# One table less to turn: the relative-position table of a decoder kernel, read already reversed

## Chip, cores and metric

The kernel runs on one core of a Trainium2 chip. The metric is the device time of one execution in microseconds (us). Three runs of the kernel before took 2072.72, 2078.66 and 2079.03 us; the median is 2078.66.

## What is computed

The reference is a decoder of four layers on 8 sequences of 256 tokens with 128 features, all float32. Each layer is `x = x + attn(norm(x))`, then a cross attention with a context, then an FFN. The change touches the self-attention of the second layer (L1), which adds a bias to its scores that depends on the distance of two tokens alone:

```python
pos = jnp.arange(n)                                   # n = 256
bucket = _relative_position_bucket(pos[None, :] - pos[:, None])   # 32 buckets
bias = jnp.transpose(rel_emb[bucket], (2, 0, 1))      # 16 heads, 256 queries, 256 keys
dots = jnp.einsum('bhid,bhjd->bhij', q, k) * 64 ** -0.5 + bias[None]
attn = jax.nn.softmax(dots, axis=-1)
```

For one head the bias has 511 different values, one for each distance from -255 to 255: a vector `vec[h]` with `bias[h, i, j] = vec[h][j - i + 255]`.

## The kernel before, in words

The eight sequences are dealt to two streams, four each. Every engine has a program of its own, and in it each stream walks through the twelve blocks of the decoder (L0_attn, L0_xattn, L0_ffn, L1_attn, ...), one sequence ("item") after another. The order in which an engine takes steps of the two streams is written out by hand, as strings of digits (`TURNS`): a step ends at a `yield`, and a digit says how many steps to take of one walk. An engine executes its instructions strictly in that order and waits at semaphores. Stream 0 is some items ahead of stream 1: when it begins L1_attn, stream 1 still has items of L0_ffn to do.

An item of L0_ffn (lines 984 to 1013) is a chain: transposes of the normalized x on TensorE, their copy to SBUF on ScalarE, a first product into two banks, a ReLU on ScalarE, a second product, a ReLU, a third product, which VectorE adds to x.

The table of the bias lies in SBUF as `rel`, 128 partitions by 16 heads by 384 floats, so that query block t reads columns `128 - 128 * t` and the next 255 of its row. It is made in four steps:

- Early in L0_attn a product makes `vec` of all heads (16 partitions), ScalarE copies it to `rel_vec`, and SyncE writes it to DRAM (`rel_vec_d`, 16 rows of 512 floats; line 2778). ScalarE waits for the end of this write before it begins L0_xattn (line 1633), since its place in SBUF is used again.
- In L0_ffn, when both streams are through with L0_xattn (the table's room in SBUF holds other things until then), SyncE reads it back with one DMA (line 2804): partition p takes for each head 384 floats from position p. Row p of the table should begin at position 127 - p; as it is read, the rows stand in the opposite order.
- At stream 0's first item of L1_attn, TensorE turns the rows around with twelve products of 512 columns with a reversed identity matrix (`flip`), into banks S0 and S1 of stream 0 in turn (lines 1087 to 1100), and ScalarE copies each result back over the table (lines 1653 to 1657). Each product waits for the copy of the one before the last.
- VectorE waits for the last copy (line 2134) and then adds the table to the scores and takes the row maxima, head by head (lines 2106 to 2114). Both streams use the table, for all eight items.

Behind the table's DMA, SyncE's program has eight large DMAs that fill two DRAM buffers of each stream with empty rows for the token sort of later layers (lines 2805 to 2812), and then the loads for the fronts of the next cross attention (line 2731).

The helpers that issue all products (`mm`, line 746), all ScalarE activations (`act`, line 1509) and all of SyncE's DMAs (`dma`, line 2684) carry one line each in the profile.

Of the kernel before, what the change touches and what calls it, by code (L numbers as in the profile page):

```python
# [8 lines left out]
F32 = mybir.dt.float32  # L9
# [7 lines left out]
B, S, D = 8, 256, 128  # L17
TOK = S // 128
H, DH = 16, 8
# [171 lines left out]
def positions_reversed():  # L191

    pos = np.arange(S, dtype=np.float32)[:, None]
    theta = pos / np.float32(10000.0) ** (np.arange(0, D, 2, dtype=np.float32) / np.float32(D))
    pe = np.stack([np.sin(theta), np.cos(theta)], axis=-1).reshape(S, D)
    return np.ascontiguousarray(pe[::-1].T.astype(np.float32))
# [45 lines left out]
def layout(v):  # L242
# [37 lines left out]
        ("L0x_v", v["L0_xattn_Wkv"][D:].T), ("L0x_o", v["L0_xattn_Wo"].T),  # L280
        ("L1x_q", by_parity(v["L1_xattn_w_q"])), ("L1x_k", by_parity(v["L1_xattn_w_k"])),
        ("L1x_p", by_parity(v["L1_xattn_w_p"])), ("L1x_v", v["L1_xattn_w_v"]), ("L1x_o", v["L1_xattn_w_o"]),
        ("pe_rev", positions_reversed()), ("flip", np.eye(128, dtype=np.float32)[::-1])]
    packs["L1a"] = [("L1a_q", v["L1_attn_Wq"]), ("L1a_k", v["L1_attn_Wkv"][:, :1024]),
                    ("L1a_v", v["L1_attn_Wkv"][:, 1024:]), ("L1a_o", tiles(v["L1_attn_Wo"]))]
    packs["rel"] = [("rel_emb", v["L1_attn_rel_emb"]), ("buckets", bucket_table())]
# [233 lines left out]
def program(nc, dram, where, out):  # L520
# [60 lines left out]
    W2 = {n: cols(region2, "L1a", n) for (p, n) in where if p == "L1a"}  # L581
    L1f = {n: cols(region2, "L1f", n) for (p, n) in where if p == "L1f"}
    rel = region2[:, width("L1a"):width("L1a") + rel_w].rearrange("p (h c) -> p h c", h=H)
    rel_flat = rel.rearrange("p h c -> p (h c)")
    ident = P["ident"]
    at_sort = width("L1a") + rel_w - width("sort")
    SORT = {n: cols(region2, "sort", n, at_sort) for (p, n) in where if p == "sort"}
# [8 lines left out]
    rel_in = streams[0].OTp[0:32, :, :].rearrange("p a c -> p (a c)")[:, 0:width("rel")]  # L596
    rel_emb, rel_buckets = (rel_in[:, where[("rel", n)][0]:where[("rel", n)][0] + where[("rel", n)][1]] for n in ("rel_emb", "buckets"))
    rel_vec = streams[1].OTp[0:H, :, :].rearrange("p a c -> p (a c)")[:, 0:2 * S - 1]
    rel_vec_d = nc.dram_tensor("rel_vec", (H, 2 * S), F32).ap()

    early_rooms = region1[:, at_rest:at_rest + 8 * TOK * S]
    bands_f = early_rooms[:, 0:3 * TOK * S]
# [139 lines left out]
    def tensor_program(e):  # L742
# [272 lines left out]
        def L1_attn(s, b, j):  # L1015
# [70 lines left out]
            values_ready, turned, OT_of = {}, {}, {}  # L1086
            if b == 0:
                yield
                p.wait_ge(rel_back_sem, 16)
                p.wait_ge(load_sem["early"], 16)  # L1090
                for k in range(rel_w // 512):
                    if k < 2:
                        yield
                        p.clear(s, "S%d" % k)
                    else:
                        yield
                        p.wait_ge(scalar_tables, PLACE + k - 1)
                    mm(s.bank[k % 2], W1["flip"], rel_flat[:, k * 512:(k + 1) * 512]).then_inc(first_full, 1)
                yield
                p.wait_ge(scalar_tables, PLACE + rel_w // 512)  # L1100
            p.next(s.exps, H)
            yield from norm(s, j)
            yield
# [401 lines left out]
    def scalar_program(e):  # L1505
# [145 lines left out]
        def L1_attn(s, b, j):  # L1651
            dw, quarter = 64, 4
            if b == 0:
                for k in range(rel_w // 512):
                    yield
                    a.wait_ge(first_full, PLACE_FULL + k + 1)
                    act(rel_flat[:, k * 512:(k + 1) * 512], s.bank[k % 2]).then_inc(scalar_tables, 1)
            yield from norm(s)

            def q_of_quarter(qu):  # L1660
                yield
                a.wait_ge(s.to_scalar, a.next(s.to_scalar))
                act(flat2(q_rooms[s.n][qu % 2]), s.S0, scale=dw ** -0.5).then_inc(s.qa_out, 1)

            def exps(n):
                Pq = s.P[:, n // 2 % 2, n % 2, :, :]
                yield
                a.wait_ge(s.heads_out, a.next(s.heads_out))
                for t in range(TOK):
                    i = act(Pq[:, t, :], Pq[:, t, :], ACT.Exp, bias=s.negm[:, t, n:n + 1], scale=-1.0, accum_out=s.sums[:, t, n:n + 1])  # L1670
                i.then_inc(s.exps, 1)
            yield from q_of_quarter(0)
            yield from from_T(s, flat2(s.v_rooms[0]), s.T)
            for g in range(10):
                if g < 8:
                    yield from exps(2 * g)
                    yield from exps(2 * g + 1)
                if 1 <= g <= 8:
                    yield from from_T(s, flat2(s.turned_P[1]), s.T)
                if g % 2:  # L1680
                    if g < 7:
                        yield from q_of_quarter((g + 1) // 2)
                    if g >= 3:
                        yield
                        a.wait_ge(s.weighed, a.next(s.weighed))
                        act(flat2(s.OT[:, :, :]), s.V).then_inc(s.OT_ready, 1)
                elif 2 <= g < 8:
                    yield from from_T(s, flat2(s.v_rooms[g // 2 % 2]), s.S1)
            yield
# [141 lines left out]
    def vector_program(e):  # L1831
# [264 lines left out]
        def L1_attn(s, b, j):  # L2096
            dw, quarter = 64, 4
            v.next(s.qa_out, 4)

            def k_of_quarter(qu):  # L2100
                yield
                v.wait_ge(s.to_vector, v.next(s.to_vector))
                v.e.tensor_copy(flat2(k_rooms[s.n][qu % 2]), s.S1).then_inc(s.kk_out, 1)
                v.next(s.kk_out)

            def add_and_max(g):
                yield
                v.wait_ge(s.to_vector, v.next(s.to_vector))
                for par in range(2):
                    h, Pq = 2 * g + par, s.P[:, g % 2, par, :, :]  # L2110
                    for t in range(TOK):
                        m = v.e.tensor_tensor_reduce(Pq[:, t, :], s.bank[par][:, t * S:(t + 1) * S], rel[:, h, 128 - 128 * t:128 - 128 * t + S],  # L2112
                                                     -1.0, 3.0e38, ALU.add, ALU.min, s.negm[:, t, h:h + 1])
                    m.then_inc(s.heads_out, 1)

            def scale(g):
                pair = slice(2 * g, 2 * g + 2)
                yield
                v.wait_ge(s.exps, v.next(s.exps, 2))
                step(v.e.reciprocal(s.rec[:, :, pair], s.sums[:, :, pair]))  # L2120
                for par in range(2):
                    for t in range(TOK):
                        room = s.P[:, g % 2, par, t, :]
                        i = ts(room, room, s.rec[:, t, 2 * g + par:2 * g + par + 1], None, ALU.mult)
                    i.then_inc(s.scaled, 1)

            def add_quarter(qu):
                if qu:
                    yield
                    v.wait_ge(s.x_part, v.now(s.x_part))  # L2130
                yield from add_x(s, b, s.x_done if qu == 3 else s.x_part)
            yield from k_of_quarter(0)
            yield
            v.wait_ge(scalar_tables, PLACE + rel_w // 512)
            for g in range(10):
                if g < 8:
                    yield from add_and_max(g)
                if 1 <= g <= 8:
                    yield
                    v.wait_ge(s.to_vector, v.next(s.to_vector))  # L2140
                    v.e.tensor_copy(flat2(s.turned_P[0]), s.T).then_inc(s.turned, 1)
                if g % 2:
                    if g < 7:
                        yield from k_of_quarter((g + 1) // 2)
                elif g >= 4:
                    yield from add_quarter(g // 2 - 2)
                if g < 8:
                    yield from scale(g)
            yield from add_quarter(3)
            yield  # L2150
# [529 lines left out]
    def sync_program(e):  # L2680
# [93 lines left out]
        def L0_attn(s, b, j):  # L2774
            if (s.n, j) == (0, 1):
                yield
                d.wait_ge(scalar_tables, REL_VEC)
                dma(rel_vec_d[:, 0:2 * S - 1], rel_vec, rel_out_sem)
            if (s.n, j) == (0, 2):
                for z in streams:  # L2780
                    yield
                    zero_rows(z)
            if (s.n, j) == (0, 3):
                yield
                d.wait_ge(tables, PLACE_CUT)
                d.wait_ge(consts_sem, PLACE_ZERO)
                half = HALF * PAIRS * S
                for par in range(2):
                    dma(streams[1].via[2, half * par:half * (par + 1)].rearrange("(c p s) -> p c s", c=COMBOS, s=S),
                        place_cut[64 * par:64 * (par + 1)], place_sem)  # L2790
                yield
                d.wait_ge(place_sem, 32)
                for par in range(2):
                    dma(phz[HALF * par:HALF * (par + 1), par].rearrange("p i s -> p (i s)"),
                        streams[1].via[2, half * par:half * (par + 1)].rearrange("(r m) -> r m", m=PAIRS * S), place_sem)
            yield

        def L0_ffn(s, b, j):
            if (s.n, j) == (1, 2 * ITEMS):
                yield  # L2800
                d.wait_ge(rel_out_sem, 16)
                for z in streams:
                    d.wait_ge(z.x_done, j)
                dma(rel, bass.AP(tensor=rel_vec_d.tensor, offset=0, ap=[[1, 128], [2 * S, H], [1, S + 128]]), rel_back_sem)
                for z in streams:
                    d.wait_ge(z.behind_zero, 1)
                for z in streams:
# [196 lines left out]
```

## Time and profile before

| | |
|---|---|
| time of the three runs, median | 2078.66 us |
| profiled execution, its own time | 2087.96 us |
| span from first to last instruction | 2086.2 us |
| mean granted TensorE clock | 0.921 of full speed |
| TensorE (PE) busy | 1720.5 us, 82% |
| VectorE (DVE) busy | 1455.4 us, 70% |
| ScalarE (ACT) busy | 1035.3 us, 50% |
| GpSimd (POOL) busy | 461.5 us, 22% |
| DMA queue of SyncE | 215.71 MB, 36.1% of 16 engines |

The page has the busy time of each engine, the same in 40 slices of the span, the DMA queues, the chain of work that ended last (at each step what released it), and the costliest groups of instructions. In that chain 47% of the span lie on TensorE, 26% on VectorE, 9% on DMA. A time in the timeline is counted from the span's start. The length of a matmul is modelled to its end in the pipeline, so lengths of neighbours overlap: the distance of two starts is the time that an instruction holds the engine.

### The profile page before, as it was taken

What the parts mean: (1) busy time and instruction counts of PE and PEld (TensorE: products, weight loads), DVE (VectorE), ACT (ScalarE), POOL (GpSimd) and SP (SyncE); (2) the same over time, 40 slices, a digit from 0 to 9 for tenths busy, and PEclk for the clock granted to TensorE, in tenths of its full rate; (3) what the DMA queues carried; (4) which work ended last, traced back from release to release, by engine and by line L of the source; (5) the groups of instructions that cost most, each with busy time, mean ns of one, the idle gap of its engine ahead of it and who ended that gap; (6) DMA issues with size and microseconds to landing.
All of it is one profiled execution on the core that took longest, in us unless ns stands there. A gap on an engine that the chain in (4) does not pass through costs nothing.

```text
span 2086.2 us, 39703 instructions
## 1 busy us (share of the span) xinstructions
PE 1720.5 (82%) x14024; PEld 1311.1 (63%) x14024; DVE 1455.4 (70%) x5662; ACT 1035.3 (50%) x2588; POOL 461.5 (22%) x448
## 2 busy tenths in 40 slices
PE   6588999999998678879998687899868868765886
PEld 5455687776776445546887465555548856554775
DVE  6689524777877578778888777778875466567643
ACT  3277525666765556656333354456434435531343
POOL 3300110000002000000556200000364544213442
PEclk9899999999999789989999799899979989976998
DMA  5334067000001978885200333323125543242356
GB/s 179 79 75 115 16 243 230 1 1 1 1 1 31 280 214 233 250 215 165 81 1 19 94 76 90 76 65 96 47 73 182 165 132 93 71 147 79 97 163 203
DMA packets 211053, 228.54 MB, mean 110 GB/s; under 512 B 16052, under 2 KB 179276, under 8 KB 210216
## 3 DMA queue, kind: packets, MB, share of 16 engines
q1 hardware_dynamic: 205864, 215.71, 36.1%
q0 software_dynamic: 4992, 10.30, 1.4%
q8 instruction: 112, 1.84, 0.4%
q14 instruction: 85, 0.70, 0.1%
HBM read 130.57 MB, written 94.98 MB: 108 GB/s over the span
## 4 chain that ended last, share of the span: by engine, by line
PE 47%; DVE 26%; DMA 9%; ACT 7%; issue 4%; POOL 3%; SPq 2%; another core or an unknown queue 1%; DVEq 0%; ACTq 0%; POOLq 0%
PE banks L746 40%; ACT P L1509 4%; DVE P L1993 4%; PE banks L1059 3%; DMA stacks<-region 2%; DMA back<-mask,block_to 2%; DVE region L1915 2%; SPq L2684 2%; DVE P L1835 2%; DVE route L1835 1%; DVE P L2092 1%; DVE region L2162 1%; PE banks L1151 1%; ACT region L1509 1%; DVE skew_room L1835 1%
## 5 line engine op out<-in xcount | busy, mean ns | idle before, releaser
L2508 POOL TENSOR_TENSOR norms<-norms,consts 128x2 f32<-128x2 f32 x112 | 81.5, 728 | 1224.5 <-DVE norms L1839 1223.9
L1509 ACT ACTIVATE P<-P,negm 128x256 f32<-128x256 f32 x512 | 240.5, 499 | 109.2 <-DVE negm L2112 64.6
L1509 ACT ACTIVATE P<-banks 128x512 f32<-128x512 f32 (+2 forms) x392 | 188.4, 511 | 162.5 <-PE banks L746 155.2
L1509 ACT ACTIVATE region<-banks 128x384 f32<-128x384 f32 (+4 forms) x221 | 108.5, 506 | 80.7 <-PE banks L746 58.8
L746 PE MATMUL banks<-xnT,region 128*128 128x256 f32 x544 | 139.3, 390 | 3.4 <-ACT xnT L1509 3.3
L746 PE MATMUL banks<-kz,qs 128*128 128x256 bf16 (+1 forms) x512 | 112.0, 280 | 34.8 <-DVE negm L1993 14.2
L746 PE MATMUL banks<-region 64*128 64x256 f32 (+6 forms) x922 | 126.7, 364 | 8.9 <-ACT region L1509 3.5
L746 PE MATMUL banks<-qv,region 128*128 128x256 bf16 (+2 forms) x512 | 117.6, 270 | 18.2 <-ACT P L1509 13.7
L746 PE MATMUL banks<-qs,kz 128*128 128x256 bf16 (+2 forms) x512 | 117.1, 270 | 16.7 <-ACT P L1509 8.2
L746 PE MATMUL banks<-kz,region 128*128 128x256 f32 x512 | 121.7, 384 | 4.0 <-DVE skew_room L1835 2.8
L2587 POOL DMA_INDIRECT back<-mask,block_to x92 | 89.6, 974 | 111.7 <-DVE mask L2340 100.7
L746 PEld LDWEIGHTS banks<-xnT,region 128*128 128x128 f32 x544 | 99.6, 194 | 21.7 <-ACT xnT L1509 7.1
L746 PEld LDWEIGHTS banks<-kz,region 128*128 128x128 f32 x512 | 95.6, 191 | 19.9 <-DVE skew_room L1835 5.1
L746 PE MATMUL banks<-bands,identb 128*128 128x160 bf16 (+1 forms) x512 | 105.0, 254 | 0.0
L1835 DVE TENSOR_TENSOR P<-P 128x512 f32<-128x512 f32 (+1 forms) x136 | 84.7, 663 | 29.0 <-ACT P L1509 27.9
L746 PEld LDWEIGHTS banks<-region 128*128 128x128 f32 (+3 forms) x922 | 80.9, 162 | 35.9 <-issue 16.1
L746 PE MATMUL banks<-P,region 128*32 128x256 f32 (+6 forms) x1408 | 92.6, 323 | 10.7 <-DVE P L1835 3.4
L2112 DVE CUSTOM_DVE_ANT_0 P<-banks,region 128x256 f32<-128x256 f32 x256 | 92.6, 419 | 9.4 <-PE banks L746 9.4
L1151 PE MATMUL banks<-perm,P 128*128 128x128 f32 x512 | 82.7, 292 | 18.3 <-ACT P L1509 10.2
L746 PE MATMUL banks<-maskT,identb 128*128 128x256 bf16 x384 | 97.2, 285 | 0.0
L1509 ACT ACTIVATE P<-banks,perm 128x512 f32<-128x512 f32 x128 | 81.8, 689 | 23.2 <-PE banks L746 22.3
L2162 DVE COPY region<-banks 128x512 f32<-128x512 f32 x128 | 86.0, 686 | 9.9 <-PE banks L1151 8.9
(292 smaller groups left out, 4465.4 us busy)
## 6 DMA issues: line engine op xcount, KB each, us to landing
stacks<-region SPq DMA_DIRECT2D x178, 192.0 KB, 3.0
sorted<-qs SPq DMA_DIRECT2D x4, 4160.0 KB
skew<-region SPq DMA_DIRECT2D x64, 256.0 KB
qs<-stacks SPq DMA_DIRECT2D x24, 384.0 KB
kz<-stacks SPq DMA_DIRECT2D x48, 192.0 KB
skew<-region SPq DMA_DIRECT2D x64, 128.0 KB
skew_room<-skew SPq DMA_DIRECT2D x32, 256.0 KB
P<-skew SPq DMA_DIRECT2D x32, 256.0 KB
```

The source lines that it names most:

```text
L746: return p.e.matmul(o, lhsT, rhs, start=start, stop=stop)
L1059: i = p.e.transpose(s.T[:, k * S + t * 128:k * S + (t + 1) * 128], s.P[:, n // 2 % 2, n % 2, t, k * 128:(k + 1) * 128], ident)
L1151: m = p.e.transpose(s.T[:, k * S + t * 128:k * S + (t + 1) * 128], s.P[:, i % 2, 0, t, k * 128:(k + 1) * 128], ident)
L1509: return a.e.activation(o, i, f, **kw)
L1835: return v.e.tensor_tensor(o, a, b, op)
L1915: step(v.e.tensor_copy(dst, t.unsqueeze(1).to_broadcast([128, dst.shape[1], S])))
L1993: m = v.e.tensor_tensor_reduce(s.P[:, 0, par, t, 0:n], s.bank[par][:, t * S + k0:t * S + k0 + n], mask_n[:, t, k0:k0 + n], -1.0, 3.0e38, A ...
L2112: m = v.e.tensor_tensor_reduce(Pq[:, t, :], s.bank[par][:, t * S:(t + 1) * S], rel[:, h, 128 - 128 * t:128 - 128 * t + S], -1.0, 3.0e38, A ...
L2162: v.e.tensor_copy(flat2(weights_of[s.n][(now - 1) % 4]), s.T).then_inc(s.turned, 1)
L2508: g.e.tensor_tensor(room[:, :, 0], room[:, :, 0], pows[:, :], ALU.pow).then_inc(done, 1)
L2587: g.e.indirect_dma_start(s.back[:, :], to, s.block_y[:, n % 2, :], None).then_inc(s.stored[n % 2], 16)
L2684: d.e.dma_start(dst, src).then_inc(sem, 16)
```

## The change

The vector is written to DRAM 16 times, one copy behind the other, from the same 16 partitions. The table is read with eight DMAs of 16 partitions each: partition p takes its rows from copy p modulo 16, and from one partition to the next the address goes up by the size of a copy less one float, so that row p begins at position 127 - p. The reversed identity, the turning products and their copies are left out; in the programs of TensorE and ScalarE empty steps stand in their place, so that the written order of the other steps is what it was. VectorE waits for the eight DMAs instead of the last copy.

```diff
-        ("pe_rev", positions_reversed()), ("flip", np.eye(128, dtype=np.float32)[::-1])]
+        ("pe_rev", positions_reversed())]
...
-    rel_vec_d = nc.dram_tensor("rel_vec", (H, 2 * S), F32).ap()
+    rel_vec_d = nc.dram_tensor("rel_vec", (16, H, 2 * S), F32).ap()
...
                 yield
-                p.wait_ge(rel_back_sem, 16)
-                p.wait_ge(load_sem["early"], 16)
-                for k in range(rel_w // 512):
-                    if k < 2:
-                        yield
-                        p.clear(s, "S%d" % k)
-                    else:
-                        yield
-                        p.wait_ge(scalar_tables, PLACE + k - 1)
-                    mm(s.bank[k % 2], W1["flip"], rel_flat[:, k * 512:(k + 1) * 512]).then_inc(first_full, 1)
-                yield
-                p.wait_ge(scalar_tables, PLACE + rel_w // 512)
+                yield from (None for _ in range(rel_w // 512 + 1))
...
-                for k in range(rel_w // 512):
-                    yield
-                    a.wait_ge(first_full, PLACE_FULL + k + 1)
-                    act(rel_flat[:, k * 512:(k + 1) * 512], s.bank[k % 2]).then_inc(scalar_tables, 1)
+                yield from (None for _ in range(rel_w // 512))
...
-            v.wait_ge(scalar_tables, PLACE + rel_w // 512)
+            v.wait_ge(rel_back_sem, 128)
...
-                dma(rel_vec_d[:, 0:2 * S - 1], rel_vec, rel_out_sem)
+                dma(rel_vec_d[:, :, 0:2 * S - 1].rearrange("b h c -> h b c"), rel_vec.unsqueeze(1).to_broadcast([H, 16, 2 * S - 1]), rel_out_sem)
...
-                dma(rel, bass.AP(tensor=rel_vec_d.tensor, offset=0, ap=[[1, 128], [2 * S, H], [1, S + 128]]), rel_back_sem)
+                for first in range(0, 128, 16):
+                    back = bass.AP(tensor=rel_vec_d.tensor, offset=127 - first, ap=[[H * 2 * S - 1, 16], [2 * S, H], [1, S + 128]])
+                    dma(rel[first:first + 16], back, rel_back_sem)
```

## Rows read from the trace of the kernel before

**Rows 1.** The page: busy us (share of the span) and instructions of each engine.
```profile
PE 1720.5 (82%) x14024; PEld 1311.1 (63%) x14024; DVE 1455.4 (70%) x5662; ACT 1035.3 (50%) x2588; POOL 461.5 (22%) x448
```
**Rows 2.** Busy time by stage: stretch, length, engines, granted clock, DMA share, GB/s.
```profile
297.40:331.90 34.50, 33.93 (x154) 25.55 (x153) 6.00 (x24) 12.69 (x20) 2.06 (x3) 1.00 1.03 338
120.00:240.00 120.00, 104.96 (x1023) 70.79 (x1021) 102.38 (x221) 87.64 (x153) 8.43 (x9) 1.00 0.32 80
820.00:840.00 20.00, 14.77 (x110) 10.39 (x108) 17.55 (x53) 9.86 (x23) 0.00 (x0) 0.83 0.74 189
```
**Rows 3.** Timeline of TensorE: start, length, line, operation, out<-in, count.
```profile
297.47 1.88 PE L746 MATMUL banks<-region 128*128 128x512 f32 x4
299.19 0.38 PE L750 MATMUL banks<-perm,region 128*128 128x128 f32 x2
...
300.26 1.89 PE L746 MATMUL banks<-xnT,region 128*128 128x256 f32 x8
...
303.71 7.07 PE L746 MATMUL banks<-kz,region 128*128 128x256 f32 x32
...
312.33 1.95 PE L746 MATMUL banks<-region,kz 128*128 128x128 f32 x16
314.12 1.88 PE L746 MATMUL banks<-region 128*128 128x512 f32 x4
315.83 0.38 PE L750 MATMUL banks<-perm,xn 128*128 128x128 f32 x2
...
320.36 7.07 PE L746 MATMUL banks<-kz,region 128*128 128x256 f32 x32
...
332.88 1.89 PE L746 MATMUL banks<-xnT,region 128*128 128x256 f32 x8
...
335.98 7.17 PE L746 MATMUL banks<-kz,region 128*128 128x256 f32 x32
```
**Rows 4.** Groups by shape, TensorE, 297 to 321 us: count | busy, mean ns | idle.
```profile
L746 PE MATMUL banks<-region 128*128 128x512 f32 x24 | 11.4, 592 | 0.0
```
**Rows 5.** Chain of waits that ended last: start, length, what.
```profile
327.68 0.39 ACT xnT L1509
328.07 0.14 issue
```
**Rows 6.** Timeline of SyncE: start, length of the issue, line, operation, out<-in.
```profile
32.46 0.33 SPq L2684 DMA_DIRECT2D rel_vec<-OTp  x1
...
277.05 0.38 SPq L2684 DMA_DIRECT2D region<-rel_vec  x1
279.15 59.40 SPq L2684 DMA_DIRECT2D sorted<-qs  x8
338.59 2.99 SPq L2684 DMA_DIRECT2D ctxT<-in_ctxT  x1
...
671.29 1.27 SPq L2684 DMA_DIRECT2D stacks<-region  x2
```
**Rows 7.** DMA issues: out<-in, count, KB each, us from issue to landing.
```profile
rel_vec<-OTp SPq DMA_DIRECT2D x1, 31.9 KB, 3.1
...
region<-rel_vec SPq DMA_DIRECT2D x1, 3072.0 KB, 11.2
...
kz<-stacks SPq DMA_DIRECT2D x48, 192.0 KB
```
**Rows 8.** Timeline of VectorE.
```profile
296.29 0.59 DVE L1840 TENSOR_SCALAR region<-x,norms 128x128 f32<-128x128 f32 x2
...
301.51 0.60 DVE L1840 TENSOR_SCALAR xn<-x,norms 128x128 f32<-128x128 f32 x2 [1.48 <-POOL norms L2508]
...
335.88 0.42 DVE L2112 CUSTOM_DVE_ANT_0 P<-banks,region 128x256 f32<-128x256 f32 x1 [3.33 <-PE banks L746]
```
**Rows 9.** Chain of waits, first layer's cross attention.
```profile
99.07 4.26 DMA kz<-stacks
```
**Rows 10.** Instructions on the tile ctxT: count, ns min/median/max, first and last start.
```profile
L746 PEld LDWEIGHTS banks<-ctxT,region x32: 186/190/337, 80.8 to 899.7; 128*128 128x128 f32 x32
```

More of the change, by code:

```diff
@@ L583, in program @@
     rel = region2[:, width("L1a"):width("L1a") + rel_w].rearrange("p (h c) -> p h c", h=H)
-    rel_flat = rel.rearrange("p h c -> p (h c)")
     ident = P["ident"]
```

## The prediction

> **What bounds the kernel now.** I read the page first: TensorE is busy for 82% of the span [rows 1], so it is the first suspect, but the share is a mean over many stages. Next came the busy time by stage. In the stretch where the relative-position table is made, 297.4 to 331.9 us, TensorE is busy 33.93 of 34.5 us at the full granted clock, while VectorE is busy for 6.00 and ScalarE for 12.69 [rows 2]. TensorE sets the pace there. The timeline of TensorE then shows what fills it [rows 3]: stream 1 walks through the last items of the first layer's FFN (first product, two groups of 8; second, 32; third, 16), and between these pieces stand the turning products of stream 0, two at a time or one. Each product shows as two instructions, so the group of 24 is the twelve products [rows 4]. The chain of waits shows a place where nothing is put between [rows 5]; SyncE's timeline and the DMA issues say when the table travels [rows 6, 7].
>
> The reader is to see in [rows 3] that the order is fixed. From the first product at 300.26 to the second at 303.71, TensorE executes the first and then two turning products, while ScalarE makes the ReLU of the first. From 332.88 to 335.98 stands the same passage without turning products: 3.10 us instead of 3.45. Most of the time of the two products is time that the ReLU needs anyway.
>
> **The change, part by part.** The terms are set against the profiled execution: 2087.96 us, of which 2086.2 are the span. It is 9.3 us above the median of the three runs, 2078.66; I carry the difference over to that median.
>
> *Twelve turning products go.* Four instructions, two products, take 299.19 - 297.47 = 1.72 us of issue on TensorE [rows 3]; one product 0.86, twelve 10.3 us. The empty steps in their place keep the written order, so no other work can move in. What is saved at each place is 1.72 or 0.86 less the wait that is late next:
> - After the third product, at 297.47 and at 314.12, two products each. Next are transposes of a normalized x. VectorE wrote the first at 296.29 for 0.59 us, the second at 301.51 [rows 8]: both are there, and nothing takes the products' place. Saved 1.72 and 315.83 - 314.12 = 1.71.
> - After the transposes of 299.19 and 315.83, one product each. The copy of the transposes on ScalarE is late next. Uncovered, it costs 0.39 + 0.14 us after the transposes' end [rows 5], and about 0.04 before it. 299.19 + 0.38 + 0.04 + 0.53 = 300.14 against 300.26: saved 0.12, at both places, since the second repeats the first.
> - Between the first and the second product, two each. By the passage without them, 3.45 - 3.10 = 0.35 saved; the passage before 320.36 repeats the pattern, so twice. The ReLU and its handing over thus take 1.72 - 0.35 = 1.37 us in which TensorE will stand.
> - Between the second and the third product, two products at one place, ahead of 312.33. It is the same ReLU on as many elements, so again 1.72 - 1.37 = 0.35.
>
> Sum: 1.72 + 1.71 + 2 x 0.12 + 3 x 0.35 = **4.72 us** of 10.3. The bounds of this edit: 10.3 if nothing stood behind the products, 0 if a later wait took it all.
>
> *The twelve copies on ScalarE behind these products go too.* ScalarE is idle for 21.8 of the 34.5 us [rows 2], and in the written order a copy comes behind the ReLU that is waited for, not ahead of it. I count nothing.
>
> *The table's reading.* Before, one DMA of 3072 KB was issued at 277.05 and landed 11.2 us later, at 288.3 [rows 6, 7]. After, eight of 384 KB, each into 16 partitions; the bytes and the runs of 384 floats are the same. VectorE now waits for the eight itself, before the first addition at 335.88 [rows 8], which by the sum moves to 331.1. That leaves 54 us. From below: 11.2 us as before. From above, by the nearest row with fewer partitions: two DMAs of 192 KB [rows 7] into 48 partitions each landed 4.26 us after the second's issue [rows 9]; eight such in a row 34 us, landed at 311, hidden by 20 us; at 4.26 us for each 192 KB, with no overlap at all, 16 x 4.26 = 68 us, landed at 345. I take something between 11 and 34: cost 0, hidden under FFN work of both streams. Without that cover VectorE would stand, with stream 1's additions to x and the exponentials on ScalarE behind it, and so TensorE.
>
> The Trainium skill has a rule that speaks against this part ("SBUF — State Buffer", section "Door 1: The DMA port swizzle"): a transfer is as fast as the ports that its partitions reach, and 16 partitions reach 4 of 16; it gives 104 GB/s for partitions 0 to 15. By the page an estimate of 3.1 MB at 104 GB/s is 30 us, and the sum stays as it is; the margin would shrink from 43 to some 22 us. No row here shows a transfer into 16 partitions.
>
> *Queue behind it.* The eight issues stand ahead of the zero rows for the sort, issued from 279.15 to 338.59 [rows 6]. One issue took 0.38 us: 3 us for eight, about 1 later than now; with the slow reading some 23. What SyncE issues next, a load of ctxT at 338.59, is for the next layer's fronts, whose next transfers leave SyncE only at 671 [rows 6]. Cost 0.
>
> *The vector's writing.* 32 KB landed in 3.1 us [rows 7]; now 16 copies, 512 KB from 16 partitions. It leaves at 32.46 [rows 6]; behind it in the queue stand the ctxT and mask loads of the first layer, first used by TensorE at 80.8 [rows 10]. At the rate of the large DMA 512 KB are 2 us; in the worst case, 16 times 3.1, it is 50 us and lands at 82, with the loads a few us behind: up to 5 us lost. I take 0, being nearer to the large transfer, which also ran in rows of under 2 KB. The reversing matrix in the early pack, 64 KB, goes as well: no gain, nothing on the path waits for the end of that pack.
>
> *Later.* From 331 on all engines work in the written order, and no transfer with a time of its own is awaited before 665. So I expect the 4.7 us to stay: 2087.96 - 4.72 = 2083.2 us profiled, 2078.66 - 4.72 = **2073.9 us** as a median.
>
> **The rivals.**
> - *The whole 10.3 us.* TensorE is 98% busy in the stretch, and no row of the stretch shows it waiting. Against it, [rows 5] shows the waits wherever no turning product covers them. 2068.4 us. It would need the empty steps to be filled.
> - *Nothing.* A later stage swallows the shift: transitions of the granted clock after 660 us fall elsewhere, or a DMA chain there starts from a fixed time. Against: what is issued there waits for x of the same streams. 2078.7 us.
> - *The table is late (slower).* It decides from 54 / 8 = 6.8 us for each 384 KB. At the upper bound of 68 us VectorE waits from 331 to 345 and everything moves by 14: 2078.66 - 4.72 + 14 = 2088 us. For it: eight transfers into 16 partitions, no row for one. Against: a third of the former rate is still enough.
> - *The clock falls (slower).* The new waits are five holes of up to 1.4 us; TensorE's share becomes (34.5 - 10.3) / (34.5 - 4.72) = 81%. With 87% the clock stood at 1.00, with 74% at 0.83, mean of a stretch with levels 1.2 and 2.4 GHz [rows 2]. A mean of 0.83 over the remaining 24 us of work would add 24 x (1/0.83 - 1) = 5 us: 2079 us. The holes are shorter than a wait for DMA as in the 74% stretch, so I don't expect it.
>
> **How the numbers follow.** Forecast 0.64, whole gain 0.13, nothing 0.12, table late 0.05, clock 0.06. What a measurement of this kernel can tell is about 0.3%, 6.2 us; the three runs spread over 6.3. The forecast, -4.7, lies inside that bound, but a scatter of 3 us puts about a third of it beyond: faster 0.64 x 0.33 + 0.12 = 0.33, slower 0.05 plus 0.01 from the others = 0.06, same 0.61. Range: down to the whole gain with some scatter, 2067, and up to no gain, 2080; the late table stays outside.
>
> **What would show it.** In the profile after: no 512-wide products on region; from one second product of stream 1 to the next 14.1 us instead of 16.65 (less 1.71 + 0.12 + 2 x 0.35); TensorE idle some 1.4 us less its pipeline's tail before each second and third product, put down to ScalarE; the first addition near 331, released by TensorE; the table landed before 315. The prediction is wrong if VectorE's wait there is released by a DMA, if the second products stand closer than 13.5 us, or if the shift at 331 isn't found again at the end.

## The result: 0.4% faster, with a stretch as forecast and a total that gains more

| | before | after |
|---|---|---|
| median time (20 runs each) | 2078.85 us (2069.99 to 2084.86) | 2070.14 us (2065.54 to 2076.30) |
| ratio, 95% interval | | 0.9962 [0.9950, 0.9974] |
| profiled execution, span | 2087.96, 2086.2 us | 2071.68, 2069.9 us |
| mean granted clock | 0.921 | 0.922 |

The medians lie 8.7 us apart. The ratio, taken over all runs, is worth -7.9 us, with an interval of -10.4 to -5.4. The forecast was -4.7 us and a median of 2073.9. The profiled executions lie 16.3 us apart, nearly twice as far as the medians: the profile of before was itself 9 us above its median, and half of the 16.3 is one place in it that has nothing to do with the change (below).

The page of the kernel after, busy time and instructions by engine, against [rows 1]:

```profile
PE 1707.6 (82%) x14000; PEld 1302.8 (63%) x14000; DVE 1456.1 (70%) x5662; ACT 1030.2 (50%) x2576; POOL 461.9 (22%) x448
```

24 matmuls and 12 ScalarE instructions are gone, and nothing was added on these engines. The next view is TensorE's timeline of the kernel after (start, length, line, operation, out<-in, count, in brackets the idle time before it and what ended it), against [rows 3]:

```profile
298.16 0.38 PE L749 MATMUL banks<-perm,region 128*128 128x128 f32 x2
...
299.02 1.99 PE L745 MATMUL banks<-xnT,region 128*128 128x256 f32 x8 [0.47 <-ACT xnT L1497]
...
302.22 7.17 PE L745 MATMUL banks<-kz,region 128*128 128x256 f32 x32 [1.21 <-ACT kz L1497]
...
310.60 2.05 PE L745 MATMUL banks<-region,kz 128*128 128x128 f32 x16 [1.21 <-ACT kz L1497]
...
312.48 0.38 PE L749 MATMUL banks<-perm,xn 128*128 128x128 f32 x2
313.34 1.99 PE L745 MATMUL banks<-xnT,region 128*128 128x256 f32 x8 [0.47 <-ACT xnT L1497]
...
316.54 7.17 PE L745 MATMUL banks<-kz,region 128*128 128x256 f32 x32 [1.20 <-ACT kz L1497]
...
332.26 7.17 PE L745 MATMUL banks<-kz,region 128*128 128x256 f32 x32
```

No 512-wide product is left in this stretch. Where two of them stood ahead of a second or third product, TensorE now stands for 1.2 us and ScalarE's ReLU ends the wait. From the place of the first turning product to the second product of the third item it was 335.98 - 297.47 = 38.51 us; it is 332.26 - 298.16 = 34.10. This stretch is 4.41 us shorter; 4.72 were forecast. From one second product to the next it is 316.54 - 302.22 = 14.32 us; it was 16.65, and 14.1 were forecast.

The chain of waits of the kernel after shows the same passage as a path, ScalarE and TensorE by turns, where [rows 5] had shown one such place:

```profile
299.02 2.01 PE banks L745 x8
301.03 0.02 issue
301.05 1.12 ACT kz L1497
302.17 0.04 issue
302.22 7.19 PE banks L745 x32
```

Busy time by stage, after, same columns as [rows 2]:

```profile
298.16:332.26 34.10, 28.83 (x150) 23.74 (x149) 6.58 (x26) 8.20 (x11) 2.06 (x3) 1.00 1.06 311
```

TensorE is busy for 85% of the stretch instead of 98%, and the granted clock stays at 1.00.

The table's transfers: SyncE's timeline of the kernel after, against [rows 6]:

```profile
31.58 0.34 SPq L2669 DMA_DIRECT2D rel_vec<-OTp  x1
...
277.75 4.34 SPq L2669 DMA_DIRECT2D region<-rel_vec  x8
282.19 76.03 SPq L2669 DMA_DIRECT2D sorted<-qs  x8
```

its DMA issues (count, KB each, median us to landing), against [rows 7]:

```profile
region<-rel_vec SPq DMA_DIRECT2D x8, 384.0 KB, 15.9
...
rel_vec<-OTp SPq DMA_DIRECT2D x1, 511.0 KB, 8.9
```

and what the view of one tile says of the eight:

```profile
L2669 SPq DMA_DIRECT2D region<-rel_vec x8: 316/476/767, 277.7 to 281.5; - x8
...
DMA to landing us min/median/max: 5.7/14.5/25.3
```

The first of the eight landed at 277.75 + 5.7 = 283.4, the last at 281.5 + 25.3 = 306.8 (taking the shortest time for the first and the longest for the last): (306.8 - 283.4) / 7 = 3.34 us for each 384 KB, 29 us in all instead of 11.2. The zero rows behind them leave until 282.19 + 76.03 = 358.2 instead of 338.6. VectorE doesn't notice; its timeline, against [rows 8]:

```profile
332.17 0.42 DVE L2097 CUSTOM_DVE_ANT_0 P<-banks,region 128x256 f32<-128x256 f32 x1 [3.33 <-PE banks L745]
```

The first addition still waits for TensorE, 25 us after the table is there. Against the profile of before it starts 335.88 - 332.17 = 3.71 us earlier; as this execution was 298.16 - 297.47 = 0.69 us late when it came to the stretch, that is 4.4 us.

### The profile page after: what moved, and what is told of

Its sections match the earlier page's. It is cut to its first block, busy times and chain, and to the rows that moved or that the text cites. A ratio compares the mean times of both kernels' runs of the same rounds, so it can differ in the third digit from the quotient of the medians.

```text
span 2069.9 us, 39649 instructions
## 1 busy us (share of the span) xinstructions
PE 1707.6 (82%) x14000; PEld 1302.8 (63%) x14000; DVE 1456.1 (70%) x5662; ACT 1030.2 (50%) x2576; POOL 461.9 (22%) x448
## 4 chain that ended last, share of the span: by engine, by line
PE 46%; DVE 26%; DMA 9%; ACT 7%; POOL 5%; issue 4%; SPq 2%; DVEq 0%; ACTq 0%; POOLq 0%
PE banks L745 38%; DVE P L1978 4%; ACT P L1497 3%; PE banks L1058 3%; DMA stacks<-region 2%; DMA back<-mask,block_to 2%; POOL sorted L2557 2%; DVE region L1900 2%; DVE P L1820 2%; SPq L2669 2%; PE banks L1139 2%; DVE route L1820 1%; ACT region L1497 1%; DVE region L2147 1%; DVE P L2077 1%
## 5 line engine op out<-in xcount | busy, mean ns | idle before, releaser
L1497 ACT ACTIVATE region<-banks 128x384 f32<-128x384 f32 (+4 forms) x209 | 101.5, 502 | 73.0 <-PE banks L745 53.4
L745 PE MATMUL banks<-qs,kz 128*128 128x256 bf16 (+2 forms) x512 | 117.0, 270 | 16.3 <-ACT P L1497 6.7
L745 PE MATMUL banks<-qv,region 128*128 128x256 bf16 (+2 forms) x512 | 117.8, 270 | 13.4 <-ACT P L1497 11.1
L745 PE MATMUL banks<-region 64*128 64x256 f32 (+5 forms) x898 | 114.2, 356 | 8.6 <-ACT region L1497 3.8
L745 PE MATMUL banks<-P,region 128*32 128x256 f32 (+6 forms) x1408 | 93.2, 325 | 10.3 <-ACT P L1497 4.1
L745 PEld LDWEIGHTS banks<-region 128*128 128x128 f32 (+3 forms) x898 | 76.0, 160 | 32.5 <-issue 13.3
```

The lines of the kernel that those rows point to most:

```text
L745: return p.e.matmul(o, lhsT, rhs, start=start, stop=stop)
L1497: return a.e.activation(o, i, f, **kw)
```

## The experiments

Theory: the gain is what the missing products took from TensorE beyond the waits that they had covered; four of the twelve carry most of it, and it is carried to the end as it is. Rivals: the products are worth their full 10.3 us; all products are worth the same; the smaller pack and its addresses help; the reading or later stages take or give something. Twelve kernels in three groups, each group beside runs of the kernel before on the same chip. A difference in us is the ratio less one, times 2078.9; "stretch" is the length that was read above, 38.51 us before and 34.10 after.

**again**: the kernel after, unaltered.

> The changed kernel unaltered, so that the others have it beside them. The stretch from the third products of both streams (298.16 us) to the second product of stream 1's last FFN item (332.26) took 34.10 us, against 38.51 before: 4.41 us, where the prediction had 4.72. The medians differ by 8.7 us. Holes theory (a product is worth its 0.86 us only where no wait stands behind it; the rest is scatter of later stages): stretch 34.1 again, and the time 4 to 5 us under the kernel before, at most 6. Throughput theory (the products are worth their full 10.3 us somewhere): 8 to 10 us under it.

2071.76 us, ratio 0.9962 [0.9947, 0.9976], -7.9 us [-11.0, -5.0]; stretch 331.23 - 297.13 = 34.10. Both the stretch and the total repeat. The total is more than the 6 us that were expected at most: a miss. By the total alone the rival of the full 10.3 us, for which 8 to 10 were expected, would be the nearer one; what speaks against it is the stretch, and below tiny_free.

**products_back**: the kernel after with twelve products and copies in their old places, a plain identity in the place of the reversed one.

```diff
-                yield from (None for _ in range(rel_w // 512 + 1))
+                p.wait_ge(rel_back_sem, 128)
...
+                    mm(s.bank[k % 2], ident, rel_flat[:, k * 512:(k + 1) * 512]).then_inc(first_full, 1)
...
```

> The changed kernel with twelve products of 512 columns and their twelve copies put back into the empty steps. They multiply with the identity, so the table stays as it was read; the 16-fold vector, the eight DMAs and the smaller pack stay. If the products alone make the difference (holes and throughput theory alike): the time of the kernel before within 2 us, the stretch 38.5 us. If the pack, its addresses or the table's transfers bring what the stretch does not show: some 4 us under the kernel before, with a stretch of 38.5.

2095.96 us, 1.0072 [1.0047, 1.0097], +15 us. This is not the fair undoing that it was meant to be. TensorE's timeline of this kernel shows why:

```profile
306.58 3.78 PE L746 MATMUL banks<-region,perm 128*128 128x512 f32 x4 [8.57 <-DMA region<-rel_vec]
310.15 0.63 PE L750 MATMUL banks<-perm,region 128*128 128x128 f32 x2
```

The products need the table, and the slow reading is late for them. So it answers another question: with the eight narrow DMAs, whatever needs the table at 298 waits for 8.57 us. The wait costs more than its length. Busy time of this kernel behind it, same columns as [rows 2]:

```profile
306.58:310.15 3.57, 3.57 (x4) 1.40 (x5) 0.00 (x0) 0.60 (x1) 0.00 (x0) 0.50 1.06 382
```

After standing for 8.57 us TensorE goes on at a granted clock of 0.50, the lower of its two levels, and two products take 310.15 - 306.58 = 3.57 us instead of 1.72. From 105 to 660 us, by the marks used further below, this kernel is 11.1 us longer than before. Only the change as a whole, which needs the table at 332, can afford the narrow DMAs.

**eight_kept**: the same without products 0, 1, 7 and 8, those behind a third product.

```diff
+KEPT = [2, 3, 4, 5, 6, 9, 10, 11]
...
+                    if k not in KEPT:
+                        continue
...
```

> As products_back, but without the four products that stand behind a third product of the FFN (the first two, and the eighth and ninth); the eight that stand ahead of a ReLU's or a copy's end stay. Holes theory: these four carry 3.4 of the 4.4 us, so the stretch takes 38.5 - 3.4 = 35.1 us. If every product were worth the same: 4/12 of 4.4, a stretch of 37.0 us.

2085.73 us, 1.0032 [1.0014, 1.0049]; spoiled by the same wait, in TensorE's timeline 9.30 us, so it says nothing on four products against eight:

```profile
307.47 0.69 PE L751 MATMUL banks<-perm,region 128*128 128x128 f32 x2 [9.30 <-DMA region<-rel_vec]
```

**pack_kept**: the reversed identity stays in the early pack, unused, and with it the size and the addresses of that pack.

```diff
-        ("pe_rev", positions_reversed())]
+        ("pe_rev", positions_reversed()), ("flip", np.eye(128, dtype=np.float32)[::-1])]
```

> The changed kernel with the reversing matrix left in the early pack, unused: 64 KB more to load at the start, and everything behind it in SBUF at the addresses of the kernel before. Holes and throughput theory: the time of the changed kernel within 2 us. Pack theory (the gain beyond the stretch comes from the pack and its addresses): 4 us above the changed kernel.

2070.74 us, 0.9963 [0.9948, 0.9977]; stretch 331.32 - 297.22 = 34.10. Pack and addresses give nothing that can be measured, and not the 4 us that they were to explain.

**products_free**: the fair undoing. Twelve products of the same shape, with copies of the same shape into rooms that are free there, but on a weight that has long been loaded, so that they don't wait for the table.

```diff
...
+                p.wait_ge(load_sem["L1a"], 16)
...
+                    mm(s.bank[m % 2], ident, W2["L1a_q"][:, 0:512]).then_inc(first_full, 1)
...
+                    act(flat2(s.OTp[:, m % 2 * 2:m % 2 * 2 + 2, :]), s.bank[m % 2]).then_inc(scalar_tables, 1)
```

> The changed kernel with twelve products (identity times the first 512 columns of the query weights) and twelve copies into rooms of OTp that are free then, in the steps where the turning products stood. Nothing waits for the table, which is read as in the changed kernel; the results of these products are not used. Holes theory: the stretch from the third products to stream 1's last second product takes 38.5 us, 4.4 more than in the changed kernel. If all of the measured gain (0.9962, some 8 us) hangs on the products: the time of the kernel before within 2 us. If some 3.5 us of it come with the rest of the change: 3 to 4 us under the kernel before.

2078.85 us, 0.9996 [0.9980, 1.0012], -0.8 us [-4.2, 2.5]: the gain is gone, though the table still comes in eight narrow DMAs and 16 copies are written. TensorE's timeline of this kernel:

```profile
297.10 1.88 PE L746 MATMUL banks<-region,perm 128*128 128x512 f32 x4
...
303.34 7.07 PE L746 MATMUL banks<-kz,region 128*128 128x256 f32 x32
...
319.99 7.07 PE L746 MATMUL banks<-kz,region 128*128 128x256 f32 x32
...
335.54 4.80 PE L746 MATMUL banks<-kz,region 128*128 128x256 f32 x21
```

Second product to second product is 16.65 us again, the stretch 38.44. So the gain hangs on the products and copies; what the transfers and the pack could give or take by themselves lies within -4.2 to 2.5 us.

**eight_free**: products_free without the four products behind a third product.

```diff
-KEPT = [0, 1, 2, 3, 4, 5, 6, 7, 8, 9, 10, 11]
+KEPT = [2, 3, 4, 5, 6, 9, 10, 11]
```

> As products_free, without the four products that stand behind a third product of the FFN. Holes theory: these four are worth 3.4 of the 4.4 us, so the stretch takes 35.1 us and the time lies within 1.5 us of the changed kernel. If every product were worth the same: 37.0 us in the stretch, and two thirds of the way back to the time with all twelve.

2073.58 us, 0.9967 [0.9952, 0.9983]. TensorE's timeline of this kernel:

```profile
296.85 0.38 PE L750 MATMUL banks<-perm,region 128*128 128x128 f32 x2
...
331.86 7.17 PE L746 MATMUL banks<-kz,region 128*128 128x256 f32 x32
```

The stretch is 35.01 us: four products carry 3.4 to 3.5 of the 4.4 us, the other eight 0.9. The total is -6.9 us [-10.0, -3.5], within the 1.5 us of the kernel after that were expected.

**four_free**: only those four are kept, the counterpart.

```diff
-KEPT = [0, 1, 2, 3, 4, 5, 6, 7, 8, 9, 10, 11]
+KEPT = [0, 1, 7, 8]
```

> As products_free, with only the four products that stand behind a third product of the FFN (first two, eighth and ninth); their results are not used. Holes theory: stretch 34.1 + 3.4 = 37.5 us, and the time 1 to 3 us under the kernel before. If every product were worth the same: 34.1 + 1.5 = 35.6 us, 5 us under it.

TensorE's timeline of this kernel:

```profile
297.53 1.88 PE L746 MATMUL banks<-region,perm 128*128 128x512 f32 x4
...
303.31 7.17 PE L746 MATMUL banks<-kz,region 128*128 128x256 f32 x32 [1.20 <-ACT kz L1511]
...
335.00 7.17 PE L746 MATMUL banks<-kz,region 128*128 128x256 f32 x32
```

The stretch is 37.47 us: eight products gone are worth 1.0. That all products are worth the same is refuted from both sides. The total, 2072.64 us, 0.9973 [0.9959, 0.9987], is 5.6 us under before, where 1 to 3 were expected: a miss on the total.

**tiny_free**: all twelve products and copies are kept, but of 16 columns instead of 512.

```diff
-                    mm(s.bank[m % 2], ident, W2["L1a_q"][:, 0:512]).then_inc(first_full, 1)
+                    mm(s.bank[m % 2][:, 0:16], ident, W2["L1a_q"][:, 0:16]).then_inc(first_full, 1)
...
```

> As products_free, with products and copies of 16 columns instead of 512: the instructions and waits are all there, the time on TensorE is not. Holes theory: stretch 34.1 us plus at most 1, and the time of the changed kernel within 2 us. If the gain that the stretch does not show (some 8 us in the medians against 4.4 in the stretch) comes from the instructions that are no longer fetched: 3 to 4 us above the changed kernel.

2075.14 us, 0.9982 [0.9965, 1.0000], -3.7 us [-7.3, 0]. The stretch is 333.04 - 298.20 = 34.84, and the hole that was 1.20 us wide is 0.85 beside two small products:

```profile
298.20 0.52 PE L746 MATMUL banks<-region,perm 128*128 128x16 f32 x4
298.57 0.42 PE L750 MATMUL banks<-perm,region 128*128 128x128 f32 x2
...
302.65 7.17 PE L746 MATMUL banks<-kz,region 128*128 128x256 f32 x32 [0.85 <-ACT kz L1511]
```

Again the ReLU ends the passage. Two small products take 298.57 - 298.20 = 0.37 us instead of 1.72. If TensorE's time counted in full, twelve would save 6 x (1.72 - 0.37) = 8.1 us, more than the interval allows; so the rival of the full 10.3 us falls in the total as well. The total is some 4 us above that of the kernel after, which is what the rival of the instructions themselves had expected, and not the 2 us at most of the main theory: a miss. Its interval reaches into that of the kernel after, so the run doesn't decide between the two.

**more_free**: products_free with five more products at the first place.

```diff
+                    for _ in range(5 if m == 0 else 0):
+                        mm(s.bank[0], ident, W2["L1a_q"][:, 0:512])
```

> As products_free, with five more products behind the third products of both streams, ahead of the first: 5 x 0.86 = 4.3 us of TensorE with nothing beside them. Stretch 38.5 + 4.3 = 42.8 us by both theories. If later stages only carry the shift on: the time of the kernel before plus 4.3, within 2. If they return it enlarged, as the medians (8) stand to the stretch (4.4): plus 7.8.

2083.95 us, 1.0025 [1.0011, 1.0039], +5.2 us [2.3, 8.1]; stretch 340.48 - 297.74 = 42.74, as expected. The interval holds both the 4.3 of a shift that is carried on as it is and the 7.8 of one that later stages enlarge. At a place with nothing behind it a product costs its full time: (42.74 - 38.44) / 5 = 0.86 us.

**one_read**: the table comes with one DMA into 128 partitions, from copy 0, as before; nothing turns its rows.

```diff
...
-                for first in range(0, 128, 16):
-                    back = bass.AP(tensor=rel_vec_d.tensor, offset=127 - first, ap=[[H * 2 * S - 1, 16], [2 * S, H], [1, S + 128]])
-                    dma(rel[first:first + 16], back, rel_back_sem)
+                dma(rel, bass.AP(tensor=rel_vec_d.tensor, offset=0, ap=[[1, 128], [2 * S, H], [1, S + 128]]), rel_back_sem)
```

> The changed kernel, with the table read by one DMA into 128 partitions from the first copy of the vector, as before; its rows then stand in the opposite order, and nothing turns them. In the changed kernel the eight DMAs landed at 306.8 us, 29 us after the first issue, and the zero rows left SyncE until 358 instead of 338.6. Hidden-reading theory: the table lands 11 us after its issue, the zero rows leave until 339, and the time is that of the changed kernel within 2 us. If the slow reading costs something that the trace does not show on TensorE: 2 us or more below it.

DMA issues and SyncE's timeline of this kernel:

```profile
region<-rel_vec SPq DMA_DIRECT2D x1, 3072.0 KB, 11.0
```

```profile
276.71 0.38 SPq L2669 DMA_DIRECT2D region<-rel_vec  x1
278.81 59.66 SPq L2669 DMA_DIRECT2D sorted<-qs  x8
```

The reading takes 11.0 us again and the zero rows leave by 338.5, but the stretch is the same, 331.22 - 297.13 = 34.09: the 18 us of the narrow reading are hidden in full there. The total is 2066.07 us, 0.9942 [0.9922, 0.9962], some 4 us under the kernel after with intervals that overlap. By its median that is the rival's side of the expectation, a cost of 2 us or more outside the stretch. With the rows in the opposite order other numbers reach the routing of the later layers, which may change their time as well; the run doesn't separate the two, so this stays open.

**before_alone**: the kernel before, one more profile.

> The kernel before, unaltered, for a second profile of it. The first one took 2087.96 us, 9 above the median. Against the changed kernel its times run 3.7 us behind up to 1920 us or so and fall back by 9 more at one place in the last FFN. If that place is an accident of this one execution: the second profile has no such step, and its end lies 4 to 8 us behind the changed kernel's. If it belongs to the kernel: the step is there again.

2082.14 us, 10.5 above the profile of after, where 4 to 8 were expected. In the first profile of before, the chain of waits had in the last FFN

```profile
1941.16 2.80 another core or an unknown queue
...
1957.36 5.01 another core or an unknown queue
```

In the second profile the chain runs through these times with no such piece, and the stage from 1860 to 1960 us is 97.5 us long instead of 105.7; all other kernels have 96.8 to 97.6. So 8 of the 9 us by which that first execution lay above its median were an accident there. The stretch is 337.81 - 299.30 = 38.51 in both.

**fill**: the empty steps are no longer where the products stood. Stream 0's first steps of L1_attn move up into the holes (its transposes behind the third products, its query projection ahead of a second product, its keys and values ahead of a third). The diff shows TensorE's program; ScalarE's is moved alike.

```diff
+            idle = (None for _ in range(rel_w // 512 + 1 if b == 0 else 0))
             if b == 0:
                 yield
-                yield from (None for _ in range(rel_w // 512 + 1))
             p.next(s.exps, H)
             yield from norm(s, j)
+            yield from itertools.islice(idle, 2)
...
             yield from values_of_quarter(0, s.T, "T")
+            yield from idle
```

> The changed kernel with stream 0's first steps of L1_attn moved up into the empty steps: transposes behind the third products, the query product in front of stream 1's second product, keys and values in front of its third; the other empty steps follow. Holes theory: three of the five holes are partly filled. Transposes cost 0.2, keys and values 1.7 in a hole of 1.2, the query product nothing; 2.7 us between 323.55 and 326.30 shrink to the ReLU's 1.2. Net 0.8 us less by the end of stream 1's last FFN item: within 2 us of the changed kernel, a little under it.

2067.17 us, 0.9937 [0.9917, 0.9956], -13.1 us [-17.3, -9.1]. TensorE's timeline of this kernel:

```profile
297.78 0.38 PE L749 MATMUL banks<-perm,xn 128*128 128x128 f32 x2
...
302.06 7.17 PE L745 MATMUL banks<-kz,region 128*128 128x256 f32 x32 [0.34 <-ACT kz L1499]
...
316.63 7.17 PE L745 MATMUL banks<-kz,region 128*128 128x256 f32 x32 [1.21 <-ACT kz L1499]
...
330.95 7.17 PE L745 MATMUL banks<-kz,region 128*128 128x256 f32 x32
```

The hole ahead of the first second product is 0.34 us instead of 1.21, the stretch 33.17: 0.93 less than after, where 0.8 were expected. The total was expected within 2 us of the kernel after and lies 5 under it. It is the fastest of the versions that make the same table, though its distance to the kernel after, 0.0025 of ratio, is about as wide as the two intervals allow (0.0023, from half-widths 0.0020 and 0.0012).

## Why the prediction was right, and the term that was mis-sized

**The twelve products.** The step held, term by term. Behind the third products 1.72 and 1.62 us were saved (forecast 1.72 and 1.71; the first is the stretch's own beginning, so no more than 1.72 can show there: from the third product to the transposes it is now 312.48 - 310.60 = 1.88 us, where two products had begun 1.79 after it). Behind the transposes 1.07 became 299.02 - 298.16 = 0.86, so 0.21 twice (forecast 0.12). Between first and second product 3.45 became 302.22 - 299.02 = 3.20, so 0.25 twice, and between second and third 8.62 became 310.60 - 302.22 = 8.38, so 0.24 (forecast 0.35 each). From the last of the second products on, where nothing was edited, 15.62 became 15.72. Sum 4.4. My model of the ReLU passage, the 3.10 us of the third item, was 0.1 too short: 3.20.

**Four products against eight.** That most of 10.3 us of TensorE is worth nothing since the ReLU and the copy need that time anyway is shown by eight_free and four_free (3.4 to 3.5 and 0.9 to 1.0 us), and fill shows it from the other side: work put into a hole costs less than it takes. The rival of the whole 10.3 us fell here: TensorE was busy for 98% of the stretch, and only 4.4 of 38.5 us went; the total alone, 5.4 to 10.4, would not have refuted it, but tiny_free's does.

**The table's reading.** Cost 0 was right for the stretch, by margin and not by speed; whether it costs something later, one_read leaves open. The first bound, 11 us, was far too short, the second, 34, near: 29 us, so a margin of 25 us was left of the 43 that the old speed would have given. The share of the DMA engines doesn't show it. From 280 to 285 us, inside the reading of both kernels, first before, then after, same columns as [rows 2]:

```profile
280.00:285.00 5.00, 5.00 (x25) 4.41 (x24) 1.18 (x7) 1.11 (x1) 0.70 (x1) 1.00 1.07 371
```

```profile
280.00:285.00 5.00, 5.00 (x25) 4.41 (x24) 1.42 (x7) 1.48 (x2) 1.12 (x2) 1.00 1.13 117
```

The engines are as busy as before and move a third. The figure of the Trainium skill that I had set against the trace ("SBUF — State Buffer", section "Door 1: The DMA port swizzle", 104 GB/s into partitions 0 to 15) is borne out: 3072 KB in 29.1 us are 108 GB/s, a mean over the eight groups of 16 partitions. That the number of partitions is the cause isn't isolated: one_read changes the partitions of a DMA and the addresses that it reads from together. The margin that I gave by this figure, some 22 us, was 54 - 30 = 24 by its own terms. products_back shows what the slow reading costs without cover: 8.57 us of a standing TensorE, and then products at half the clock. The rival of the late table fell.

**The clock.** At 85% and with holes of 1.2 us the granted clock stayed at 1.00; that rival fell in this stretch. The 85% are more than the 81% that I had worked out. The drop that I had feared came at this place only behind the waits of 8.57 us in products_back and 9.30 us in eight_kept, where TensorE went on at 0.50.

**Queue and vector.** 18 to 20 us more for the zero rows cost nothing in the stretch (one_read has the same); the vector's 16 copies landed in 8.9 us instead of 3.1, and the ctxT load behind them left at 39.52 instead of 36.38, also at no cost that products_free could show.

**Later.** "So I expect the 4.7 us to stay" is the term that was mis-sized. The sum was 4.7; the total is 7.9, interval 5.4 to 10.4, and again and pack_kept repeat it (7.9 and 7.7). The measured median, 2070.14, lies in the forecast's range of 2067 to 2080, but some 3.5 us of the gain don't come from the stretch. That the range holds them is luck: its lower end was drawn for the whole 10.3 us, another mechanism, which the stretch refutes.

| kernel | stretch, us | against before | total against before [95%] |
|---|---|---|---|
| after | 34.10 | -4.4 | -7.9 [-10.4, -5.4] |
| again | 34.10 | -4.4 | -7.9 [-11.0, -5.0] |
| pack_kept | 34.10 | -4.4 | -7.7 [-10.8, -4.8] |
| fill | 33.17 | -5.3 | -13.1 [-17.3, -9.1] |
| one_read | 34.09 | -4.4 | -12.1 [-16.2, -7.9] |
| eight_free | 35.01 | -3.5 | -6.9 [-10.0, -3.5] |
| tiny_free | 34.84 | -3.7 | -3.7 [-7.3, 0] |
| four_free | 37.47 | -1.0 | -5.6 [-8.5, -2.7] |
| products_free | 38.44 | -0.1 | -0.8 [-4.2, 2.5] |
| more_free | 42.74 | +4.2 | +5.2 [2.3, 8.1] |

Where the extra arises can be narrowed. By marks at the same VectorE instructions, the stage from 105 to 660 us is 553.4 us long before (553.3 in the second profile, 553.4 in products_free) and 549.0 after, again and in pack_kept, 548.8 in one_read: just the stretch. The stage from 960 to 1140 is 180.8 to 181.0 in all fourteen profiles. Several other stages scatter by 2 to 8 us from one execution to the next. The one with a difference that goes with the stretch is the fourth layer's self-attention, 1700 to 1860 us: 162.4 to 166.3 us in before (twice), products_free, more_free, products_back and eight_kept, 159.8 to 161.5 in the eight kernels with a shorter stretch. The means, 164.1 and 160.9, lie 3.2 us apart, near what is missing. This stage was picked out of eleven after the fact, with one execution of each kernel. There the granted clock moves, but two pieces of this stage, cut at the same VectorE instructions, show that it isn't the whole of it. Of each piece, first after, then products_free, same columns as [rows 2]:

```profile
1791.18:1801.80 10.62, 8.16 (x103) 5.79 (x101) 2.94 (x12) 7.11 (x17) 0.70 (x1) 1.00 0.48 119
1796.84:1809.10 12.26, 9.78 (x108) 7.25 (x104) 2.94 (x12) 7.23 (x17) 0.70 (x1) 0.86 0.53 126
```

```profile
1831.40:1839.69 8.29, 6.69 (x45) 5.03 (x45) 4.15 (x15) 3.51 (x10) 1.39 (x2) 0.86 0.19 47
1838.45:1848.11 9.66, 8.51 (x45) 6.42 (x45) 4.15 (x15) 3.51 (x10) 1.39 (x2) 0.62 0.17 45
```

Both pieces are longer in products_free, at a lower clock. In before the first of them takes 12.00 us at a clock of 1.00, and in pack_kept, which has the gain, the second takes 9.44. So the lower clock may be a cause or a mark of other waiting. It isn't the time of arrival at this stage either: before comes there at 1692.6 us, after at 1692.0 and fill at 1693.7. The pack is excluded (pack_kept). That the transfers make the extra is unlikely (products_free has them and stands at -0.8 us), though its interval just reaches an extra of 3.5. That later stages enlarge a shift whatever its sign is neither shown nor excluded by more_free. The number of instructions is not decided: tiny_free has all of them and no extra in its total, with an interval that allows one. In the fourth layer's stage it doesn't order the kernels: tiny_free, with all 36, has 161.5 us there; eight_kept and eight_free, with the same 24, have 163.2 and 161.3. So the stage is likely and the mechanism is open. It was a term that I set to zero because everything behind 331 waits for x of the same streams; that argument covers fixed times, not a stage whose own length varies.

**The chances.** I had put the limit of what can be told at 0.3% and given a gain beyond it 0.33. The gain is 0.38%, beyond that limit, with an interval, 0.26 to 0.50, that reaches back over it.

## What to carry to other kernels

In an order written out by hand, price a removed instruction by the wait that is late next at its own place, not by its busy time: here four products with nothing late behind them gave 3.4 us and eight that covered a ReLU or a copy gave 0.9 to 1.0. Leave no empty step where the work stood; moving later work into these holes gave another 0.9 us in the stretch. A strided read that needs few partitions per DMA can replace work on an engine, but only with cover: it took 29 us instead of 11, and a reader that came at 298 instead of 332 waited for 8.6 us and went on at half the clock.

## What the runs showed of the hardware that was not expected

- DMA engines at a share of 1.13 moved 117 GB/s into 16 partitions at a time, at 1.07 into 128 partitions 371: the share doesn't tell a slow transfer from a fast one. Eight such DMAs in a row on one queue, to different partitions, landed 3.34 us apart, and took 29 us where one DMA of the same bytes took 11; no run has one of the eight alone.
- TensorE, after standing for 8.57 us in products_back, went on at a granted clock of 0.50 for the next 3.57 us; holes of 1.2 us in the kernel after left the clock at 1.00.
- Executions of one kernel on one core scatter by 10 to 15 us (after: 2065.54 to 2076.30 in 20 runs), and several stages behind 660 us by 2 to 8 us each, while the stage from 960 to 1140 repeats to 0.2. A single pair of profiles, 16.3 us apart here, is no measure of a change of 8 us.
